# Group norms in fewer small operations, and the last block's sum on VectorE beside ScalarE's squares

### What does this kernel compute?

```python
def _gn(v, G=16, eps=1e-05):
    B_, C_, H_, W_ = v.shape
    g = v.reshape(B_, G, C_ // G, H_, W_)
    m = jnp.mean(g, axis=(2, 3, 4), keepdims=True)
    s = jnp.var(g, axis=(2, 3, 4), keepdims=True)
    return ((g - m) / jnp.sqrt(s + eps)).reshape(v.shape)
...
x = x + _L0_conv_ref(_gn(x), L0_conv_weight, L0_conv_bias)            # 3x3, quantised to int8
x = x + _L1_conv_ref(_gn(x), L1_conv_weights1, L1_conv_weights2)      # low modes of a 2-D transform
x = x + _L2_conv_ref(_gn(x), L2_conv_conv_w, L2_conv_conv_b)          # 5x5 depthwise, filter pooled from the image
x = x + _L3_conv_ref(_gn(x), L3_conv_conv_w, L3_conv_bn_gamma, L3_conv_bn_beta, L3_conv_bn_mean, L3_conv_bn_var)
```

### Which lines change?

- `group` is divided by 8 x 16384 in place of 8, so that sums go into the matmul undivided; the first of the three norms in an image, which comes from bn_stats, multiplies by the number of pixels instead.
- The epsilon is put among the sums: column 16 of the sums of squares holds EPS x 16384 once and for all, and column 16 of the sums holds 0. The sums of the second norm move to columns 7 to 15, so that the reduction goes over 7 to 16.
- The variance is formed with opposite sign and times 4, in one fused and one plain operation in place of three; the root is taken of its negative, and is then twice the standard deviation; the refinement has two fused operations behind the reciprocal in place of four.
- For the third norm, the last block's plain sum is a reduction by VectorE; ScalarE makes only its squares. The factors of the normalisation come from one fused operation, in place of three, and `std` is made behind the signal.

```diff
--- before.py
+++ after.py
@@ -37,7 +37,7 @@
 UN = RT * PW
 OUTS = [16 * (NT // 4 - (k > 1)) for k in range(4)]
 ARENA = 27968
-LINKS = 89
+LINKS = 78
 ADDS = 8 + 7
 NADDS = ADDS * NPAIR
 NTWO = 3 * NPAIR
@@ -139,8 +139,8 @@
         mv, mom, ve, sd, rstd, tmp1, nmr, std = col(2), col(2), col(1), col(1), col(1), col(1), col(1), col(1)
         pb, bp, b0c, b2c = col(1), col(1), col(1), col(1)
         be = col(9)
-        sums2 = col(32)
-        sm2, sq2 = sums2[:, 0:16], sums2[:, 16:32]
+        sums2 = col(34)
+        sm2, sq2 = sums2[:, 0:17], sums2[:, 17:34]
         mq = col(1)
         small_sums = sums2.rearrange("p (s n) -> p s n", s=2)
         bnc, bnsc = col(4 * TAPS3), col(2 * TAPS3)
@@ -624,7 +624,7 @@
 
             def root(b, g):
                 act.wait_ge(s_ve, b * 3 + (g + 1))
-                A.activation(sd, ve, ACT.Sqrt).then_inc(s_sd, 1)
+                A.activation(sd, ve, ACT.Sqrt, scale=-1.0).then_inc(s_sd, 1)
 
             for b in range(B):
 
@@ -675,9 +675,9 @@
                     src = rows(RT * t0 + 1, RT * tiles)
                     dst = unused[:, 0:TILE * tiles].rearrange("p (r w) -> p r w", w=WO)
                     act.wait_ge(s_sum1, b * 18 + (2 * n + 1))
-                    A.activation(dst, src, ACT.Identity, accum_out=sm2[:, n:n + 1]).then_inc(s_sum1, 1)
+                    A.activation(dst, src, ACT.Identity, accum_out=sm2[:, n + 7:n + 8]).then_inc(s_sum1, 1)
                     act.wait_ge(s_sum1, b * 18 + (2 * n + 2))
-                    A.activation(dst, src, ACT.Square, accum_out=sq2[:, n:n + 1]).then_inc(s_sum1, 1)
+                    A.activation(dst, src, ACT.Square, accum_out=sq2[:, n + 7:n + 8]).then_inc(s_sum1, 1)
 
                 for n in range(7):
                     sums1(n, 4 * n, 4)
@@ -701,6 +701,13 @@
                     act.wait_ge(s_conv2, b * (4 * NBLK) + (4 * blk + 2))
                     act.wait_ge(s_mid, b * (2 * NBLK) + (2 * blk + 4))
                     A.copy(third, psum[:, 6 + p, :]).then_inc(s_third, 1)
+
+                def squares(blk):
+
+                    act.wait_ge(s_edge, b * NBLK + (blk + 1))
+                    act.wait_ge(s_sum2, b * (2 * NBLK) + 2 * blk + 1)
+                    A.activation(unused[:, 0:2 * TILE].rearrange("p (r w) -> p r w", w=WO), rows(8 * blk + 1, RP), ACT.Square,
+                                 accum_out=sq2[:, blk:blk + 1]).then_inc(s_sum2, 2)
 
                 def sums(j, p):
 
@@ -738,7 +745,7 @@
                 copy_third(jl, 0)
                 sums(jl, 0)
                 copy_third(jl, 1)
-                sums(jl, 1)
+                squares(2 * jl + 1)
                 root(b, 2)
 
                 act.wait_ge(s_rstd, b + 1)
@@ -970,8 +977,7 @@
             pre(V.tensor_reduce(tmp4, by_batch(mx), AX.X, ALU.max))
             pre(V.tensor_reduce(tmp5, by_batch(mn), AX.X, ALU.min))
             pre(V.tensor_reduce(st8[:, 0:4], by_batch(sm), AX.X, ALU.add))
-            pre(V.tensor_reduce(st8[:, 4:8], by_batch(sq), AX.X, ALU.add))
-            V.tensor_scalar(st8, st8, 1.0 / (HO * WO), None, ALU.mult).then_inc(s_mom0, 1)
+            V.tensor_reduce(st8[:, 4:8], by_batch(sq), AX.X, ALU.add).then_inc(s_mom0, 1)
             v.wait_ge(s_mom0ps, 1)
             pre(V.tensor_copy(mu0, sbk[:, 0:4]))
             pre(V.tensor_tensor(ve0, mu0, mu0, ALU.mult))
@@ -1017,6 +1023,8 @@
             ins.then_inc(s_parts, 1)
             v.wait_ge(s_parts, 1)
 
+            V.memset(sm2[:, 16:17], 0.0)
+            pre(V.memset(sq2[:, 16:17], EPS * HO * WO))
             v.wait_ge(s_mx0, 16)
 
             for b in range(B):
@@ -1026,24 +1034,27 @@
 
                     if g == 0:
                         link(V.bn_aggr(mv, bnst[:, :]))
-                        link(V.tensor_tensor(tmp1, mv[:, 0:1], mv[:, 0:1], ALU.mult))
-                        V.tensor_tensor(mv[:, 1:2], mv[:, 1:2], tmp1, ALU.add).then_inc(s_gnin, 1)
+                        link(V.tensor_scalar(tmp1, mv[:, 1:2], EPS, None, ALU.add))
+                        link(V.scalar_tensor_tensor(out=mv[:, 1:2], in0=mv[:, 0:1], scalar=mv[:, 0:1], in1=tmp1,
+                                                    op0=ALU.mult, op1=ALU.add))
+                        V.tensor_scalar(mv, mv, float(HO * WO), None, ALU.mult).then_inc(s_gnin, 1)
                     else:
-                        link(V.tensor_reduce(mv, small_sums[:, :, 0:(9 if g == 1 else 16)], AX.X, ALU.add))
-                        V.tensor_scalar(mv, mv, 1.0 / (HO * WO), None, ALU.mult).then_inc(s_gnin, 1)
+                        V.tensor_reduce(mv, small_sums[:, :, (7 if g == 1 else 0):17], AX.X, ALU.add).then_inc(s_gnin, 1)
 
                 def norm_var(g):
 
                     v.wait_ge(s_gnps, b * 3 + (g + 1))
                     link(V.tensor_copy(mom, sbk[:, 0:2]))
-                    link(V.tensor_tensor(tmp1, mom[:, 0:1], mom[:, 0:1], ALU.mult))
-                    link(V.tensor_tensor(ve, mom[:, 1:2], tmp1, ALU.subtract))
-                    V.tensor_scalar(ve, ve, 0.0, EPS, ALU.max, ALU.add).then_inc(s_ve, 1)
+                    link(V.scalar_tensor_tensor(out=tmp1, in0=mom[:, 0:1], scalar=mom[:, 0:1], in1=mom[:, 1:2],
+                                                op0=ALU.mult, op1=ALU.subtract))
+                    V.tensor_scalar(ve, tmp1, 4.0, -4.0 * EPS, ALU.mult, ALU.min).then_inc(s_ve, 1)
 
                 def norm_root(g):
 
                     v.wait_ge(s_sd, b * 3 + (g + 1))
-                    rsqrt(link, rstd, ve, sd, tmp1)
+                    link(V.reciprocal(nmr, sd))
+                    link(V.scalar_tensor_tensor(out=tmp1, in0=nmr, scalar=nmr[:, 0:1], in1=ve, op0=ALU.mult, op1=ALU.mult))
+                    link(V.scalar_tensor_tensor(out=rstd, in0=tmp1, scalar=3.0, in1=nmr, op0=ALU.add, op1=ALU.mult))
 
                 def group_norm(g):
 
@@ -1278,12 +1289,14 @@
                 low2(NBLK // 2 - 1, 1)
                 add_conv2(NBLK // 2 - 1, 0)
                 add_conv2(NBLK // 2 - 1, 1, last=True)
+                v.wait_ge(s_edge, b * NBLK + NBLK)
+                link(V.tensor_reduce(sm2[:, 15:16], rows(HO - RP + 1, RP), AX.XY, ALU.add))
                 v.wait_ge(s_sum2, b * (2 * NBLK) + (2 * NBLK + 1))
                 group_norm(2)
 
-                link(V.tensor_tensor(std, ve, rstd, ALU.mult))
-                link(V.tensor_tensor(nmr, mom[:, 0:1], rstd, ALU.mult))
-                V.tensor_scalar(nmr, nmr, -1.0, None, ALU.mult).then_inc(s_rstd, 1)
+                V.scalar_tensor_tensor(out=nmr, in0=mom[:, 0:1], scalar=-1.0, in1=rstd, op0=ALU.mult, op1=ALU.mult
+                                       ).then_inc(s_rstd, 1)
+                V.scalar_tensor_tensor(out=std, in0=ve, scalar=-0.25, in1=rstd, op0=ALU.mult, op1=ALU.mult)
                 for k in range(2):
                     V.memset(b_t[k][:, 0:PW], 0.0).then_inc(s_guard, 1)
                     V.memset(xp[k][64:96, :].bitcast(F32), 1.0).then_inc(s_ones, 1)
@@ -1376,7 +1389,7 @@
 
     p = np.arange(P)
     put("ident", np.eye(P))
-    put("group", ((p[:, None] % C) // 2 == (p[None, :] % C) // 2) / 8.0)
+    put("group", ((p[:, None] % C) // 2 == (p[None, :] % C) // 2) / (8.0 * HO * WO))
     w = 2.0 * np.pi / W
     l = np.arange(MODES)
     k = np.concatenate([np.arange(MODES), np.arange(-MODES, 0)])
```

### What did one profiled run look like?

One profiled execution on the slowest core, in us unless ns is written; L12 is line 12 of the kernel. 1 busy time (PEld: TensorE's weight loads), 2 busy tenths in 40 slices (PEclk: granted clock), 3 DMA queues, 4 the chain that ended last, 5 costly groups with the idle time before them and its releaser, 6 DMA issues. The chain is left out here.

```text
span 3276.0 us, 45677 instructions
## 1 busy us (share of the span) xinstructions
PE 2748.8 (84%) x12765; PEld 2135.7 (65%) x12765; DVE 2654.4 (81%) x3575; ACT 1817.2 (55%) x2351; POOL 1831.2 (56%) x1296
## 2 busy tenths in 40 slices
PE   0087698899989779799989769889998977979998
PEld 0036586777747658577765658677775765857776
DVE  8986987788884888688888598778888489868887
ACT  7753655656552655566655265566655265556654
POOL 2013272799940446299990327279994044629998
PEclk9998899999997889899999689999999788989999
DMA  6732002899840200789880200289985020078984
GB/s 252 251 102 71 1 0 69 228 223 227 188 155 3 68 0 0 189 217 228 208 212 35 71 1 0 69 226 224 226 188 155 2 69 0 0 189 216 229 209 113
DMA packets 116199, 419.22 MB, mean 128 GB/s; under 512 B 16565, under 2 KB 30693, under 8 KB 105354
## 3 DMA queue, kind: packets, MB, share of 16 engines
q1 hardware_dynamic: 96058, 374.65, 44.5%
q10 hardware_dynamic: 18432, 38.54, 3.3%
q0 software_dynamic: 1616, 4.90, 0.5%
HBM read 340.57 MB, written 75.26 MB: 127 GB/s over the span
## 5 line engine op out<-in xcount | busy, mean ns | idle before, releaser
L920 POOL TENSOR_TENSOR work<-work 128x512 f32<-128x512 f32 x960 | 1283.3, 1342 | 411.0 <-DVE work L1340 310.4
L575 PE MATMUL psum<-workr,w 128*128 128x512 f32 (+1 forms) x5760 | 1366.0, 397 | 67.2 <-ACT workr L792 50.6
L575 PEld LDWEIGHTS psum<-workr,w 128*128 128x128 f32 (+1 forms) x5760 | 1085.9, 189 | 346.6 <-issue 51.4
L1331 DVE SCALAR_TENSOR_TENSOR work<-psum,work 128x512 f32<-128x512 f32 x1152 | 738.2, 679 | 34.0 <-POOL work L920 21.4
L544 PE MATMUL psum<-workr 128*128 128x512 f32 x2304 | 550.9, 401 | 21.5 <-DVE workr L1228 21.5
L894 POOL TENSOR_TENSOR work<-img 128x520 f32 (+1 forms) x256 | 387.7, 1545 | 283.7 <-DVE workr L1200 254.3
L544 PEld LDWEIGHTS psum<-workr 128*128 128x128 f32 x2304 | 439.7, 191 | 134.2 <-issue 24.7
L884 POOL TENSOR_TENSOR work<-work 128x1024 f32<-128x1024 f32 x40 | 112.9, 2856 | 479.1 <-DVE work L1113 479.1
L772 ACT CAST workr<-psum 128x650 fp32r<-128x650 f32 x128 | 90.0, 703 | 419.2 <-DVE psum L1307 419.2
L440 PE MATMUL psum<-work,taps 128*128 x1152 | 261.6, 391 | 44.4 <-DVE work L1064 44.4
L1304 DVE TENSOR_TENSOR psum<-psum,work 128x650 f32<-128x650 f32 x128 | 107.9, 843 | 208.4 <-ACT psum L765 208.2
(11 more groups left out here) (188 smaller groups left out, 3506.1 us busy)
## 6 DMA issues: line engine op xcount, KB each, us to landing
work<-gn_dram SPq DMA_DIRECT2D x256, 585.0 KB, 10.6
work<-gn_dram SPq DMA_DIRECT2D x256, 146.2 KB, 3.9
work<-gn_dram SPq DMA_DIRECT2D x128, 292.5 KB, 4.8
work<-in_x SPq DMA_DIRECT2D x16, 2048.0 KB, 7.3
img<-in_x SPq DMA_DIRECT2D x32, 1024.0 KB, 11.4
work<-in_mixw SPq DMA_DIRECT2D x64, 512.0 KB, 5.3
out_x<-work ACTq DMA_DIRECT2D x120, 256.0 KB, 6.2
gn_dram<-img SPq DMA_DIRECT2D x24, 1040.0 KB, 16.6
```

Of the source, the lines that this page charges most:

```text
L575: mm = T.matmul(bank(m % 6), w5[wt][0:kr, P * n:P * n + P], ft[0:kr], start=(i == 0), stop=(i == 4))
L920: G.tensor_tensor(acc_t[v], acc_t[v], pd_t[(9 * v + n) % 6], ALU.add).then_inc(s_acc, 1)
L1331: V.scalar_tensor_tensor(out=tile4(pd_t[m % 6]), in0=tile4(psum[:, m % 6, :]), scalar=0.0, in1=rv[:, q, y0:y0 + RT, x0:x0 + WO], op0=ALU.m ...
```

### How long did it take before?

| | |
|---|---|
| time, median of 3 runs | 3263.21 us (3260.43 to 3278.74) |
| the profiled execution's own time | 3277.86 us |
| span of the profiled execution | 3276.0 us |
| mean granted clock of TensorE in it | 0.93 |
| TensorE busy | 2748.8 us, 84% of the span |
| VectorE busy | 2654.4 us, 81% |
| ScalarE busy | 1817.2 us, 55% |
| GpSimd busy | 1831.2 us, 56% |

### Faster or slower?

The kernel now needs 1.2% less time.

The changed kernel takes 3236.4 us (median of 6 executions, 3225.61 to 3242.21), beside 3278.63 us for the kernel before (6 executions, 3260.43 to 3279.85). The ratio is 0.9882 with a 95% interval of 0.9851 to 0.9913: faster by 1.2%, 42 us by the medians. The three executions of before that the prediction knew had a median of 3263.21 us; three more came with this comparison, and all of those lie at 3278.6 to 3279.9.

A forecast was written before the change was run, and what follows sets the result against it. Different engines bound different stages, with waits on tiny VectorE chains at three places per image; 4 x 2.85 = 11.4 us plus 0.2 us for the prologue's dropped division gave 11.6 us, so 3252 us, range 3243 to 3262 us.

The forecast's parts named there:

- Ahead of the third norm: After the last block's edge fix, sum on VectorE beside ScalarE's squares leaves one pass of about 1.2 us; saves about 1.1 us.
- The rest of the third norm: Chain loses division 0.2, variance step 0.2, root 0.4, before normalisation 0.4 us; scalar reads cost 0.06 each; about 2.2 with sum.
- The second norm: VectorE busy throughout, TensorE waits 5.97 us for it; four steps fewer, less two scalar reads: about 0.65 us per image.
- The first norm: One step added ahead of a matmul that comes late by itself, VectorE's later products needed later still; counted as nothing.
- The step that failed: Claim that no later stage can give the 11.6 us saving back, since an image's stages follow one another.
- a way to end slower: Saving is smaller than the 18 us spread; if TensorE's granted clock settles as in the longest run, near 3267 us.
- the matmul comes late by itself: At the first norm, VectorE idles 4.46 us before the matmul's result, so the added step was counted as nothing.
- Faster by over 0.5%: Outcome for the whole kernel given chance 0.15, beside 0.80 for within 0.5% and 0.05 for slower by over 0.5%.

### Why was the prediction wrong?

The forecast was 3252 us (3243 to 3262), 11.6 us under the 3263 known then. The main cause of the measured 42 us is TensorE's clock in the transform behind the first norm (in each image, 270 matmuls that follow 128 transposes and a pause of 1 us). In the profiled execution of before that transform ran at half clock in three of the four images (49.2 us in place of 33.1), in that of after in one. An image with such a fall took 778.1 to 778.2 us in the kernel before, and 761.2 to 761.4 us where the fall was kept away: 17 us for each, so two falls fewer are 34 of the 40.6 us between the two traces, and the shorter chains the rest, some 7 us. Two experiments show it. The kernel before with nothing added but five 512-column matmuls, whose products are never read, in the 1 us pause ahead of that transform took 3227.8 us beside 3278.5; the changed kernel padded with tiny operations until its chains were as long as before took 3280.0. That the shift of the stages took falls away and did not add some was luck as far as the prediction goes: nothing in it says which way.

- Ahead of the third norm (the last of the three taken within each image), 1.1 us per image were to come from running sum and squares side by side. The reduction took 1.22 us (1.2 was estimated), and 1.1 us came (2.36 to 1.25 us from ScalarE's start on the last block to the next reduction). Right.
- The rest of the third norm was to lose six chain steps, less two scalar reads, 2.2 us with the sum. The chain went from 6.20 us to 3.90 to 4.10 us: 2.1 to 2.3. A fused operation with a scalar from memory took 0.22 us beside 0.16, as charged. Right.
- The second norm was to give 0.65 us and gave 0.65. The first norm was counted at nothing for its chain, which is right: with one step more ahead of a matmul that comes late by itself, VectorE's idle time before the result shrank from 2.80 to 2.54 us, in images with the clock up.
- The step that failed: "No later stage seems able to give it back, since the stages of an image follow one another." It takes every stage as a fixed duration. TensorE's stages have two, and which of them comes depends on when the stage stands. With the sum on VectorE beside the squares as the only change, an image took 778.1 to 778.3 us as before: what the third norm saved (1.0 us) was given back in the next stretch (0.9 us). With the clock held up in both kernels by the five matmuls, the 11.4 us of the chains were worth 5.5 us by the medians (3227.8 to 3222.3), 8.6 or 1.8 by the two levels on which the changed kernel's four executions lie. And with the pause left as it is, the same shift took the clock's fall out of two images, 34 us, three times what the chains gave.
- The clock did stand in the prediction, but only as a way to end slower, put down to chance for either kernel. The signs were in the trace and the times: the first norm's 4.46 us of idle time, read as "the matmul comes late by itself", is 1.7 us longer than in the first image of the same trace, where the clock is up (2.80 us), and the 18 us between the three first executions was one step of the clock, not noise to be averaged. Faster by over 0.5% had a chance of 0.15.
- The base was off too. Of 33 executions of the kernel before in all sessions, 3 lie at 3225 to 3229 us, 3 at 3244 to 3245, 8 at 3260 to 3263, 17 at 3277 to 3280 and 2 at 3295. The two near 3263 that set the first median were not the commonest case.

Those five steps are some 17 us apart, what one fall costs, and the executions that were profiled fit a count of half-clock transforms: 3277.9 us has three, 3295.1 (the changed kernel padded to the old length of its chains) four, 3278.6 (the kernel before with the sum on VectorE alone) three, 3237.3 (the changed kernel), 3238.7 (its fewer small operations alone) and 3238.1 (the changed kernel with six tiny copies more per image) one, and the two kernels with the pause filled none. For the executions without a trace the count is inferred. The Trainium skill, "TensorE: Matmul & The Clock Gate", section "What's actually happening", says that the gate's clockwork runs free and does not start anew with the kernel, so that the point of transition differs from run to run. That executions of one program differ here in their number of falls, by up to 70 us, agrees with that. The same section puts the penalty of the ramp, the time until the clock is up, under 1% of a typical kernel's span for modelling. These falls come in the middle of the kernel, and their spread alone is 2.1% (70 of 3278 us), so here the measurement decides.

What the traces add on the timing: in the six kernels whose pause was left as it is, images 2 to 4, the transposes ahead of the pause began 61.23 to 61.44 us after the clock had last gone up wherever it then fell (12 images), and 61.48 to 62.91 us after it wherever it did not (6 images). So the images differ, by as little as 0.04 us, in where the pause stands to the clock's own steps. This is a regularity of these traces; nothing was varied to test it alone.

Open: what makes a pause of 0.98 us cost the clock at the one distance and not at the other, and what decides in the first image, where it fell in the padded kernel alone. Two executions of the changed kernel lie between the steps, at 3240.6 and 3242.2 us (mean granted clock 0.943). They are some 5 us above its two at 3235.5 and 3237.3 (0.940), much as the longer pair with the pause filled, 3225.2 and 3226.8 (0.949), is 6 to 8 us above the shorter, 3219.2 and 3219.3 (0.945 and 0.946); no trace shows what the longer ones do differently. It was not tried whether another filling of the pause does as well.

### What carries over to other kernels?

Where one program's executions fall on separate steps, look for one stage with two durations before costing a change of a few microseconds; the granted clock of the same stage in each image shows it. Compare two versions with the clock held up in both, here by five matmuls with unread products in a 1 us pause, which were worth 51 us where 39 VectorE operations fewer, on shorter chains, were worth 2 to 9. A small saving ahead of a stretch whose clock comes and goes by time may be kept, given back (0.9 of 1.0 us in one kernel) or returned nearly four times over (42 us for 11.4).

### What did the hardware show that was not expected?

A pause of 1.0 us after 14.2 us in which TensorE was busy all the time was followed, about 2 us later, by a fall to half clock in three of four images of the kernel before. It stayed down for most of the transform, in which TensorE was busy throughout: the mean granted clock over its 49.2 us is 0.65, against 1.00 over the same 270 matmuls where no fall came. In the second image it was down from 1021.9 to 1056.0 us, and it rose 2.0 us after eight 512-column matmuls had begun:

```profile
1021.90:1056.00 34.10, 34.10 (x154) 32.88 (x154) 3.74 (x15) 1.96 (x4) 0.00 (x0) 0.50 0.00 0
```
```profile
1054.04 4.64 PE L463 MATMUL psum<-work,consts 128*128 128x512 f32 x8
```

With the pause filled by 512-column bf16 matmuls no fall came in eight images of two traces. And an image of 778 us kept its length to 0.2 us when 1.0 us of its chains was taken out by putting one sum on VectorE.
